# The first block's attention scores without the stack: scores from queries and masked keys directly, weight loads earlier in the queue, row maxima transposed ahead of the second norm

## The chip, the cores and the metric

The kernel runs on one core of a Trainium2 chip. The metric is device time in microseconds, the median of several executions; beside it one execution was taken with the hardware profiler. TensorE multiplies matrices (PE in the profile, PEld its weight loads), VectorE (DVE), ScalarE (ACT) and GpSimd (POOL) work elementwise, and SyncE (SP) issues most transfers. Each engine works through its own list of instructions in order and waits on semaphores for the others.

## The reference

Two layers over `x` (2 x 1024 rows of 256) and a context of 2 x 64 rows of 192. Each of the four steps is a residual on a layer norm of `x`:

```python
x = x + L0_xattn(layernorm(x), ctx)   # 16 heads of 16: softmax(q k^T / 4) v, then relu(out @ W1 + b1) @ W2 + b2
x = x + L0_ffn(layernorm(x))          # 8 experts, top 2: relu(x wi^T + bi + lora_e) wo^T + bo, times a gate
x = x + L1_xattn(layernorm(x), ctx)   # one head of 256: softmax(q k^T) v
x = x + L1_ffn(layernorm(x))          # x weight^T + pooled(x) @ disha
```

## The kernel before, in words

The 2048 rows are 8 blocks of 256 (`NBLK`), each handled as two tiles of 128 rows (`NT`). Numbers that need more than the fast matmul's precision are split into a high and a low part (`_h`, `_l`), and a product is three passes: high by high, low by high, high by low.

`body(a, f, c, h)` is written once for each engine. In step i it does the first attention of block a = i, the experts of block f = i - 1, the last two layers of block c = i - 2, and the first norm, the queries and the row maxima of block h = i + 1. The order on each engine is the order in `body`, written out by hand; nothing is planned by a program. Ahead of the steps stands an opening that makes keys, queries, row scores and values of block 0.

**Scores through a stack.** For scores of 16 heads with 64 keys, one matmul a pair of heads is done: the contraction runs over 112 rows, `SROWS`. Of these, 96 are three stacks of 32 rows (high keys with high queries, high keys with low queries, low keys with high queries), and the last 16 subtract each head's row maximum. The query side (`stack`, `QS`) is filled by 12 transfers a block, `stack_q`: four for each of the three stacks, queued on SP, in block 0 half of them on ScalarE. The key side (`ks`, `KS`) is built once: VectorE's `diagonal` puts keys of two heads into a block diagonal form, `keys_out` writes it to DRAM, and `keys_in` reads it back in the layout of the stack.

**Row maxima.** `a_row_scores` multiplies the high queries with masked keys (`kb`, `KB`: keys repeated 8 times, each copy with one head's rows kept), VectorE's `row_max` takes each head's maximum into `mx`, `a_max_transposes` turns it on TensorE into a bank of PSUM, and ScalarE's `maxima` copies it into the last 16 rows of the stack.

**Attention.** `a_scores(b, d)` makes the scores of four heads in one of the banks `S_(0)`, `S_(1)`; `exps` takes exponentials; from the third of four on, a score waits for the exponential two before it to free its bank. `a_attend` multiplies with the values and sums the weights; VectorE's `attended` takes the reciprocal of the sums and multiplies. ScalarE and GpSimd split the result for the hidden layer.

**Opening and queues.** In the opening VectorE runs the statistics, the low parts, the diagonals (`kd_h`, `kd_l`), the masked keys, the low queries, the two row maxima, the first values (`first_values`, twice), the low half of `w1`, and a copy of the query weights' mean. GpSimd runs the residual's sum `xr`, `indicators` (twice, for the maxima's key side) and the masked keys of the second batch (two operations). SP queues inputs, keys and the stack first, then block 1's input, and behind it the weights that block 0 needs later (`kv1`, `w2`, `ga`, `wi`, `lb`, `wo` and small ones). `filler` matmuls on zeros stand where TensorE waits.

At the end of a step TensorE runs, in this order: the second layer's high products, the transposes of the second norm (`transposes(2, a, ...)`, after ScalarE's normalised tiles), the low products (`f_out`), the transposed maxima of the next block, the gate's product, and the first base products.

Of the kernel before, what the change touches and what calls it, by code (L numbers as in the profile page):

```python
# [5 lines left out]
F32R = mybir.dt.float32r  # L6
# [54 lines left out]
def build(nc, io):  # L61
# [143 lines left out]
    kt1 = temp("kt1", [P, KC * P])  # L205
    CTX, CTXD, WK1, WV1 = 2 * D, 2 * D, 0, 2 * D
# [9 lines left out]
    BANKS = (I_(0), I_(1), S_(0), S_(1))  # L216
    TURN, SCORES, ETS = (T_(0), S_(0)), (T_(1), S_(1)), (ET, ET_END)
# [7 lines left out]
    with block:  # L225
        @block.sync
        def _(sp):
# [52 lines left out]
            keys_out(0, 0)  # L280
            keys_out(1, 0)
            sp.wait_ge(S("kd_out0"), 16)
            keys_in(0, 0, 0)
            keys_in(0, 1, 0)
            sp.wait_ge(S("kd_out1"), 16)
            keys_in(1, 2, 0)
            stack_q(0, 0)
            stack_q(0, 1, (0, 1))
            load_x(1)
            for r in range(3):  # L290
                sp.wait_ge(S(f"qstack{r}"), 16 * GPC)
# [4 lines left out]
            keys_out(0, 1)  # L296
            keys_out(1, 1)
# [5 lines left out]
            sp.wait_ge(S("kd_out0"), 32)  # L303
            keys_in(0, 0, 1)
            keys_in(0, 1, 1)
            sp.wait_ge(S("kd_out1"), 32)
            keys_in(1, 2, 1)
# [15 lines left out]
        def _(pe):  # L323
# [75 lines left out]
            def a_scores(b, d):  # L399

                if d == 0:
                    if b % BPB == 0:
                        pe.wait_ge(S(f"ks{b // BPB}"), 16 * 3)
                        pe.wait_ge(S("ks_ind"), b // BPB + 1)
                    for r in range(3):
                        pe.wait_ge(S(f"qstack{r}"), (b + 1) * 16 * GPC)
                    pe.wait_ge(S("mstack"), (b + 1) * NT)
                if d >= 2:
                    pe.wait_ge(S("ex"), b * DPAIRS + d - 1)
# [3 lines left out]
                last.then_inc(S("sc"), 1)  # L413

# [173 lines left out]
            def query_means():  # L588

                pe.wait_ge(S("consts"), 1)  # L590
                parts = [as32(t["wq"][:, c * D:(c + 1) * D]) for t in (wh, wl) for c in range(KC)]
                for n, part in enumerate(parts):
                    last = mm(I_(1)[:, 0:D], avg[:, 0:1].broadcast_to([P, P]), part, start=n == 0,
# [17 lines left out]
            def constant_row():  # L611

                pe.wait_ge(S("ld_wo"), 16)
                for f in range(NFF):
# [12 lines left out]
            def values1():  # L627
                pe.wait_ge(S("ld_kv1"), 16)
                pe.wait_ge(S("centred"), 2)
# [89 lines left out]
            def body(a, f, c, h):  # L719
# [25 lines left out]
                else:  # L745
# [4 lines left out]
                    if a == 0:  # L750
                        filler(I_(0), 2)
# [5 lines left out]
                    a_scores(a, 3)  # L757
                    if F_:
# [1010 lines left out]
```

## Time and profile before

| what | value |
|---|---|
| median of 3 runs | 321.34 us (321.0 to 322.16) |
| the profiled execution, its own time | 321.65 us |
| its span in the trace | 319.6 us |
| TensorE busy | 308.2 us (96%), 2469 matmuls |
| weight loads busy | 282.1 us (88%) |
| VectorE busy | 234.0 us (73%) |
| ScalarE busy | 169.6 us (53%) |
| GpSimd busy | 160.2 us (50%) |
| TensorE's granted clock, mean | 0.99 of full speed |

The span runs from the first to the last instruction; the execution's own time has what lies around it. Matmuls overlap in the pipeline and their ends are modelled, so a busy TensorE is not one at its peak. In the chain of waits each piece is followed back to what released it, so that its pieces add up without overlap.

### The profile page before, as it was taken

To read this page: it belongs to the slowest core of one execution; us is meant where nothing else is said; L and a number is where in the kernel's file an instruction comes from. 1 tells how busy PE (TensorE), PEld (TensorE's weight loads), DVE (VectorE), ACT (ScalarE), POOL (GpSimd) and SP (SyncE) were. 2 spreads that over 40 slices of the span, in tenths; PEclk is the share of its full clock that TensorE was granted. 3 is DMA by queue.
4 is the path that set the end of the run, shared out by engine and by line. 5 is a ranking of instruction groups with operands and counts; after the bars stand their busy time and mean duration, and the time that the engine had idled before them with its cause. 6 is when DMAs were issued, how large, how long until landed. Compare 5 with 4: busy or idle time off the path is not lost.

```text
span 319.6 us, 6467 instructions
## 1 busy us (share of the span) xinstructions
PE 308.2 (96%) x2469; PEld 282.1 (88%) x2469; DVE 234.0 (73%) x648; ACT 169.6 (53%) x346; POOL 160.2 (50%) x155
## 2 busy tenths in 40 slices
PE   8989999999999999999999999999999999999982
PEld 6758897998989998999989998999899989999961
DVE  3966775967886877867796689678878779356666
ACT  4357655772675347545647367635753574434520
POOL 1664773794065805572286407560557144713561
PEclk9999999999999999999999999999999999999996
DMA  7599730014101340114020422033012200000000
GB/s 256 153 241 371 194 81 2 0 27 95 47 2 19 74 126 0 18 45 121 35 19 17 91 92 15 4 91 109 0 18 61 73 2 2 2 12 23 0 33 33
DMA packets 16861, 20.80 MB, mean 65 GB/s; under 512 B 3104, under 2 KB 12832, under 8 KB 16576
## 3 DMA queue, kind: packets, MB, share of 16 engines
q1 hardware_dynamic: 14800, 16.97, 20.3%
q10 hardware_dynamic: 2032, 3.44, 3.0%
q8 instruction: 19, 0.31, 0.5%
q14 instruction: 10, 0.08, 0.1%
HBM read 11.48 MB, written 2.63 MB: 44 GB/s over the span
## 4 chain that ended last, share of the span: by engine, by line
PE 82%; DVE 7%; ACT 5%; SPq 2%; POOL 1%; DMA 1%; issue 1%; DVEq 0%; POOLq 0%
PE psI L332 14%; PE psI L490 14%; PE psP L341 11%; PE psI L341 10%; PE psS L341 6%; PE psT L332 4%; PE psP L425 3%; PE psS L411 2%; PE psP L426 2%; PE psT L557 2%; PE psT L356 2%; PE psS L388 2%; PE psP L654 1%; PE psS L332 1%; PE psP L678 1%; PE psP L466 1%
## 5 line engine op out<-in xcount | busy, mean ns | idle before, releaser
L1554 POOL TENSOR_TENSOR rs<-ve,mhalf 128x2 f32<-128x2 f32 x30 | 21.9, 729 | 97.7 <-DVE ve L1159 97.7
L1573 POOL TENSOR_TENSOR hid_l<-r,hid_h 128x512 fp32r<-128x512 f32 x32 | 42.2, 1331 | 16.8 <-ACT hid_h L932 16.8
L927 ACT ACTIVATE r<-psI,first 128x256 f32<-128x256 f32 x60 | 25.1, 474 | 19.9 <-PE psI L490 19.9
L490 PE MATMUL psI<-at_h,lb_h 128*128 128x256 f32 x120 | 35.0, 292 | 0.1
L1252 DVE SCALAR_TENSOR_TENSOR r<-psI,nbi,r 128x256 f32<-128x256 f32 x60 | 26.1, 477 | 11.5 <-PE psI L490 11.5
L490 PE MATMUL psI<-at_l,lb_h 128*128 128x256 f32 x120 | 33.8, 282 | 0.0
L490 PE MATMUL psI<-at_h,lb_l 128*128 128x256 f32 x120 | 33.7, 281 | 0.0
L1567 POOL TENSOR_TENSOR hs_l<-hs,hs_h 128x512 fp32r<-128x512 f32 x16 | 20.8, 1305 | 22.0 <-ACT hs_h L912 21.2
L1193 DVE RECIPROCAL rec<-psP 128x256 f32<-128x256 f32 x16 | 28.1, 1754 | 2.7 <-PE psP L426 2.7
L858 ACT ACTIVATE xn<-xmid,nmr,rs 128x256 f32<-128x256 f32 x16 | 8.8, 594 | 38.0 <-POOL nmr L1558 38.0
L896 ACT ACTIVATE ex<-psS 128x512 f32<-128x512 f32 x32 | 18.3, 598 | 17.8 <-PE psS L411 17.7
L490 PEld LDWEIGHTS psI<-at_h,lb_h 128*128 128x128 f32 x120 | 22.6, 188 | 4.0 <-issue 3.6
L332 PE MATMUL psI<-xtf_h,wi_h 128*128 128x256 f32 x120 | 25.9, 298 | 0.0
L332 PE MATMUL psI<-xtf_h,wi_l 128*128 128x256 f32 x120 | 24.0, 282 | 0.0
L332 PE MATMUL psI<-xtf_l,wi_h 128*128 128x256 f32 x120 | 24.0, 281 | 0.0
L890 ACT ACTIVATE stack<-psP 16x1024 fp32r<-16x1024 f32 x16 | 16.2, 1014 | 13.0 <-PE psP L397 12.8
L932 ACT ACTIVATE hid_h<-r 128x512 fp32r<-128x512 f32 x32 | 19.6, 629 | 6.0 <-DVE r L1252 6.0
L490 PEld LDWEIGHTS psI<-at_h,lb_l 128*128 128x128 f32 x120 | 22.6, 189 | 0.0
L490 PEld LDWEIGHTS psI<-at_l,lb_h 128*128 128x128 f32 x120 | 22.6, 188 | 0.0
L332 PEld LDWEIGHTS psI<-xtf_h,wi_h 128*128 128x128 f32 x120 | 18.3, 189 | 2.4 <-issue 2.2
L332 PEld LDWEIGHTS psI<-xtf_h,wi_l 128*128 128x128 f32 x120 | 18.4, 188 | 0.0
L332 PEld LDWEIGHTS psI<-xtf_l,wi_h 128*128 128x128 f32 x120 | 18.4, 188 | 0.0
(274 smaller groups left out, 869.7 us busy)
## 6 DMA issues: line engine op xcount, KB each, us to landing
stack<-qu_h SPq DMA_DIRECT2D x60, 64.0 KB, 2.0
xin<-in_x SPq DMA_DIRECT2D x8, 256.0 KB, 2.9
stack<-qu_l SPq DMA_DIRECT2D x30, 64.0 KB, 2.0
out<-x ACTq DMA_DIRECT2D x7, 256.0 KB, 2.0
xn<-in_xt SPq DMA_DIRECT2D x5, 256.0 KB, 3.0
raw_wi<-in_wi SPq DMA_DIRECT2D x1, 1024.0 KB, 8.5
raw_wo<-in_wo SPq DMA_DIRECT2D x1, 1024.0 KB, 10.9
kv<-in_kv SPq DMA_DIRECT2D x2, 384.0 KB, 5.4
```

The source lines that it names most:

```text
L332: last = mm(out, lhs(a, c), rhs(b, c), start=start and q == 0 and k == 0, stop=stop and q == 2 and k == n - 1, **kw)
L341: last = mm(out, lhs(a, c), rhs(b, c), start=start and (a, b) == pairs[0] and i == 0 and k == 0, stop=stop and k == len(chunks) - 1, skip_ ...
L490: last = mm(bank[:, k * T:(k + 1) * T], (WH, WL)[x]["lb"][:, 0, f * P:(f + 1) * P], AT[y][:, which, :], start=False, stop=q == 2, skip_gro ...
L890: A(QS[3 * PW:SROWS, :, t * P:(t + 1) * P], P_(1)[t * MXW:t * MXW + HEADS, 0:P].unsqueeze(1).broadcast_to([HEADS, PAIRS, P]), ACT.Identity ...
L896: A(EX[:, 2 * d:2 * d + 2, :], S_(d % 2).rearrange("p (k n) -> p k n", k=2), ACT.Exp, scale=SCALE).then_inc(S("ex"), 1)
L927: last = A(R1[:, f, :], bank[:, k * T:(k + 1) * T], ACT.Relu, bias=cols[:, BI + f:BI + f + 1])
L932: A(HH[:, 2 * u:2 * u + 2, :], R1[:, 2 * u:2 * u + 2, :], ACT.Identity).then_inc(S("hidh"), 1)
L1193: V.reciprocal(REC[:, m, :], P_(m)[:, T:2 * T]).then_inc(S("rec"), 1)
L1252: last = V.scalar_tensor_tensor(out=R1[:, f, :], in0=bank[:, k * T:(k + 1) * T], scalar=nbi[:, f:f + 1], in1=R1[:, f, :], op0=MAX, op1=ADD)
L1554: G_.tensor_tensor(rs[:, :], ve[:, :], mhalf[:, :], ALU.pow).then_inc(S(f"ln{j}_rs"), 1)
L1567: G_.tensor_tensor(HS[1][:, two, :], HS32[:, two, :], as32(HS[0][:, two, :]), ALU.subtract).then_inc(S("hsl"), 1)
L1573: G_.tensor_tensor(HL[:, two, :], R1[:, two, :], as32(HH[:, two, :]), ALU.subtract).then_inc(S("hidl"), 1)
```

## The change

In block 0 the first three stacks are no longer used. Instead `opening_scores` multiplies masked keys with queries, in three passes (high by high, high keys by low queries, low keys by high queries), and accumulates into four banks (`OPENING`); the masked low keys `kb_low` are new and made by VectorE. `a_scores` of block 0 then only adds the 16 rows that subtract the maxima. The stack transfers of block 0 leave SP and ScalarE; the diagonals, the key transfers and the copy of the query weights' mean move from the opening into step 0, behind the second `attended`; the loads stand right behind the first inputs. The query means on TensorE move behind block 0's scores; the copy of the maxima in block 0 is split between ScalarE and VectorE; two fillers go. In every step `a_max_transposes` moves ahead of the second norm's transposes.

```diff
...
     kt1 = temp("kt1", [P, KC * P])
+    kb_low = temp("kb_low", [P, KV_B], F32R)
+    KBL = r3(kb_low, KC)
     CTX, CTXD, WK1, WV1 = 2 * D, 2 * D, 0, 2 * D
...
     BANKS = (I_(0), I_(1), S_(0), S_(1))
+    OPENING = (S_(0), S_(1), I_(0), I_(1))
     TURN, SCORES, ETS = (T_(0), S_(0)), (T_(1), S_(1)), (ET, ET_END)
...
             sp.dma_start(vrows[:, :], io["vrows"]).then_inc(S("ld_vrows"), 16)
-            keys_out(0, 0)
-            keys_out(1, 0)
-            sp.wait_ge(S("kd_out0"), 16)
-            keys_in(0, 0, 0)
-            keys_in(0, 1, 0)
-            sp.wait_ge(S("kd_out1"), 16)
-            keys_in(1, 2, 0)
-            stack_q(0, 0)
-            stack_q(0, 1, (0, 1))
             load_x(1)
-            for r in range(3):
-                sp.wait_ge(S(f"qstack{r}"), 16 * GPC)
             sp.dma_start(kv1[:, :], io["kv1"]).then_inc(S("ld_kv1"), 16)
...
             load("wi")
-            keys_out(0, 1)
-            keys_out(1, 1)
             load("lb")
...
             sp.dma_start(GWR[:, :, KEYS:KEYS + D], io["wc"].rearrange("p (c n) -> p c n", c=KC)).then_inc(S("ld_wc"), 16)
-            sp.wait_ge(S("kd_out0"), 32)
-            keys_in(0, 0, 1)
-            keys_in(0, 1, 1)
-            sp.wait_ge(S("kd_out1"), 32)
-            keys_in(1, 2, 1)
+            for b in range(BATCH):
+                keys_out(0, b)
+                keys_out(1, b)
+            sp.wait_ge(S("kd_out0"), 16 * BATCH)
+            sp.wait_ge(S("kd_out1"), 16 * BATCH)
+            for b in range(BATCH):
+                keys_in(0, 0, b)
+                keys_in(0, 1, b)
+                keys_in(1, 2, b)
             for b in range(1, NBLK):
...
                 if d == 0:
+                    if b in (1, BPB):
+                        pe.wait_ge(S(f"ks{b // BPB}"), 16 * 3)
                     if b % BPB == 0:
-                        pe.wait_ge(S(f"ks{b // BPB}"), 16 * 3)
                         pe.wait_ge(S("ks_ind"), b // BPB + 1)
-                    for r in range(3):
-                        pe.wait_ge(S(f"qstack{r}"), (b + 1) * 16 * GPC)
+                    for r in range(3 if b > 0 else 0):
+                        pe.wait_ge(S(f"qstack{r}"), b * 16 * GPC)
                     pe.wait_ge(S("mstack"), (b + 1) * NT)
+                if b == 0:
+                    for k in range(2):
+                        last = mm(OPENING[d][:, k * T:(k + 1) * T], KS[3 * PW:SROWS, 2 * d + k, :],
+                                  QS[3 * PW:SROWS, 2 * d + k, :], start=False, stop=True, skip_group_check=True)
+                    last.then_inc(S("sc"), 1)
+                    return
                 if d >= 2:
...
                 last.then_inc(S("sc"), 1)
+
+            def opening_scores(d):
+
+                if d == 0:
+                    pe.wait_ge(S("ql"), KC)
+                    pe.wait_ge(S("kbl"), 1)
+                pe.wait_ge(S("mx"), 1 if d < 2 else 2)
+                for k in range(2):
+                    m, g = divmod(2 * d + k, GPC)
+                    at = slice(g * P, (g + 1) * P)
+                    for i, (keys, q) in enumerate(((KB, 0), (KB, 1), (KBL, 0))):
+                        mm(OPENING[d][:, k * T:(k + 1) * T], keys[:, m, at], QU[q][:, m, :],
+                           start=k == 0 and i == 0, stop=False, skip_group_check=True)
...
                 pe.wait_ge(S("consts"), 1)
+                pe.wait_ge(S("v0"), 1)
                 parts = [as32(t["wq"][:, c * D:(c + 1) * D]) for t in (wh, wl) for c in range(KC)]
                 for n, part in enumerate(parts):
-                    last = mm(I_(1)[:, 0:D], avg[:, 0:1].broadcast_to([P, P]), part, start=n == 0,
+                    last = mm(T_(0)[:, D:2 * D], avg[:, 0:1].broadcast_to([P, P]), part, start=n == 0,
                               stop=n == len(parts) - 1)
...
                 pe.wait_ge(S("ld_wo"), 16)
+                pe.wait_ge(S("centred"), 2)
                 for f in range(NFF):
...
                 pe.wait_ge(S("ld_kv1"), 16)
-                pe.wait_ge(S("centred"), 2)
                 for b in range(BATCH):
...
                     if a == 0:
-                        filler(I_(0), 2)
+                        a_scores(a, 3)
+                        query_means()
                     a_attend(a, 0)
...
                         f_second(f, 1)
-                    a_scores(a, 3)
                     if F_:
+                        a_scores(a, 3)
                         f_base(f, 2)
...
                     pe.wait_ge(S("z"), (c + 1) * NT)
+                if H_:
+                    a_max_transposes(h)
                 if A_:
...
                     f_out(f, 1, high=False)
-                if H_:
-                    a_max_transposes(h)
                 if A_:
...
             values(T_(0)[:, 0:D], kv0, 0).then_inc(S("v0_ps"), 1)
-            filler(P_(1), 2)
+            opening_scores(0)
+            opening_scores(1)
             a_max_transposes(0)
+            opening_scores(2)
+            opening_scores(3)
             values(T_(1)[:, 0:D], kv0, 1).then_inc(S("v0_ps"), 1)
-            query_means()
             for i in range(NBLK):
...
                 act.wait_ge(S("mxT_ps"), b + 1)
-                for t in range(NT):
+                for t in range(NT if b > 0 else 1):
                     A(QS[3 * PW:SROWS, :, t * P:(t + 1) * P],
...
                 act.wait_ge(S("sc"), b * DPAIRS + d + 1)
-                A(EX[:, 2 * d:2 * d + 2, :], S_(d % 2).rearrange("p (k n) -> p k n", k=2), ACT.Exp,
+                A(EX[:, 2 * d:2 * d + 2, :], (OPENING[d] if b == 0 else S_(d % 2)).rearrange("p (k n) -> p k n", k=2), ACT.Exp,
                   scale=SCALE).then_inc(S("ex"), 1)
...
                 act.dma_start(raw[n][:, :], io[n]).then_inc(S("ld_" + n), 16)
-
-            def stack_q(half, r, g):
-
-                dst = stack[PW * r:PW * r + PW, :].rearrange("p (m g n) -> p m g n", m=KC, g=GPC)[:, :, g, :]
-                act.dma_start(as32(dst), as32(QU[half][PW * g:PW * g + PW, :, :])).then_inc(S(f"qstack{r}"), 16)
...
             queries(0)
-            act.wait_ge(S("qh"), KC)
-            for g in range(GPC):
-                stack_q(0, 2, g)
-            act.wait_ge(S("ql"), KC)
-            for g in (2, 3):
-                stack_q(1, 1, g)
             maxima(0)
...
                     attended(a, 1)
+                if a == 0:
+                    dve.wait_ge(S("centred"), 1)
+                    V.tensor_copy(wqm[:, :], T_(0)[:, D:2 * D]).then_inc(S("centred"), 1)
+                    diagonal(kd_h, kt0_h, "kd_h")
+                    diagonal(kd_l, kt0_l, "kd_l")
                 if f == 0:
...
                                        op0=ADD, op1=SUB).then_inc(S("kt0_l"), 1)
-            diagonal(kd_h, kt0_h, "kd_h")
-            low(1, 0, XTA, T_(1))
-            dve.wait_ge(S("kt0_l"), KC)
-            diagonal(kd_l, kt0_l, "kd_l")
             V.tensor_tensor(r3(kb, BATCH * KC)[:, 0:KC, :].rearrange("p m (h k) -> p m h k", h=8),
...
                             kmask.unsqueeze(1).unsqueeze(3).broadcast_to([P, KC, 8, KEYS]), MULT).then_inc(S("kb0"), 1)
+            low(1, 0, XTA, T_(1))
+            dve.wait_ge(S("kt0_l"), KC)
+            V.tensor_tensor(KBL.rearrange("p m (h k) -> p m h k", h=8),
+                            as32(kt0_l[:, :]).rearrange("p (m b k) -> p m b k", m=KC, b=BATCH)[:, :, 0].unsqueeze(
+                                2).broadcast_to([P, KC, 8, KEYS]),
+                            kmask.unsqueeze(1).unsqueeze(3).broadcast_to([P, KC, 8, KEYS]), MULT).then_inc(S("kbl"), 1)
             V.tensor_scalar(nbi[:, :], cols[:, BI:BI + NFF], -1.0, None, MULT).then_inc(S("nbi"), 1)
...
             row_max(0, 1, psI)
+            dve.wait_ge(S("mxT_ps"), 1)
+            V.tensor_copy(QS[3 * PW:SROWS, :, P:2 * P],
+                          P_(1)[MXW:MXW + HEADS, 0:P].unsqueeze(1).broadcast_to([HEADS, PAIRS, P])).then_inc(
+                S("mstack"), 1)
             dve.wait_ge(S("ld_vrows"), 16)
...
             first_values(1, T_(1)[:, 0:D])
-            dve.wait_ge(S("centred"), 1)
-            V.tensor_copy(wqm[:, :], I_(1)[:, 0:D]).then_inc(S("centred"), 1)
             dve.wait_ge(S("nbi"), 1)
...
             pool.wait_ge(S("xres"), 1)
-            pool.wait_ge(S("kb0"), 1)
+            pool.wait_ge(S("kbl"), 1)
             indicators(0)
```

## Rows read from the trace of the kernel before

**Rows 1.** The page, chain of work that ended last, by engine.
```profile
PE 82%; DVE 7%; ACT 5%; SPq 2%; POOL 1%; DMA 1%; issue 1%; DVEq 0%; POOLq 0%
```

**Rows 2.** Stretches: us, then busy us of each engine, TensorE's clock, DMA.
```profile
116.30:150.50 34.20, 34.20 (x294) 32.30 (x293) 26.33 (x78) 19.14 (x41) 17.09 (x17) 1.00 0.19 45
```

**Rows 3.** Chain of waits, first 62 us: start us, us, what.
```profile
12.81 0.61 SPq L269
...
16.71 2.35 DMA stack<-qu_l
...
19.41 0.49 PE psS L411 x2
...
23.06 1.77 DVE rec L1193
...
26.99 0.44 DVE o L1195
...
48.78 0.47 PE psS L411 x4
```

**Rows 4.** Timeline, first 50 us, all engines: start us, us, engine, line, operation.
```profile
8.13 1.28 POOL L1590 TENSOR_TENSOR xr<-xin,kept 128x512 f32<-128x512 f32 x1 [1.04 <-DMA kept<-in_kept]
...
14.11 1.22 DVE L1189 TENSOR_REDUCE mx<-psI 128x16 f32<-128x1024 f32 x1
...
16.33 1.21 DVE L1476 TENSOR_TENSOR w_l<-raw_w,w_h 128x1024 fp32r<-128x1024 f32 x1
16.38 2.05 ACT L890 ACTIVATE stack<-psP 16x1024 fp32r<-16x1024 f32 x2 [4.30 <-PE psP L397]
16.38 1.03 PE L593 MATMUL psI<-wq_h,avg 128*128 128x256 f32 x4
...
17.25 1.03 PE L593 MATMUL psI<-wq_l,avg 128*128 128x256 f32 x4
...
17.95 2.29 POOL L1691 TENSOR_TENSOR kb<-kt_h,first 128x512 fp32r<-128x512 f32 x2
...
20.30 0.75 DVE L1148 BATCH_NORM_STATS2 st<-xin 128x6 f32<-128x256 f32 x2 [1.56 <-DMA xin<-in_x]
...
21.45 0.16 DVE L1159 TENSOR_SCALAR ve<-mv 128x2 f32<-128x2 f32 x1
...
21.87 0.66 PE L425 MATMUL psP<-ex,v 128*32 128x256 f32 x8
...
29.38 2.40 POOL L1671 TENSOR_TENSOR w_l<-raw_w,w_h 128x1024 fp32r<-128x1024 f32 x1 [0.70 <-ACT w_h L965]
...
33.99 5.79 SPq L260 DMA_DIRECT2D stack<-qu_h  x8
```

**Rows 5.** Chain of waits, 61 to 66 us.
```profile
62.47 1.43 PE psS L341 x12
63.90 0.44 PE psT L356 x4
```

**Rows 6.** Tile v, VectorE: duration in ns, least, median, most.
```profile
L1491 DVE TENSOR_TENSOR v<-v,vrows x2: 426/573/720, 15.7 to 17.9; 128x256 f32<-128x256 f32 x2
```

**Rows 7.** Tile kd_h: durations in ns, and its transfers' landing.
```profile
L1480 DVE TENSOR_TENSOR kd_h<-kt_h,first x2: 413/955/1497, 7.9 to 8.2; 128x256 fp32r<-128x256 f32 x2
...
DMA to landing us min/median/max: 1.7/5.0/8.4
```

**Rows 8.** Chain of waits, 111.5 to 116.4 us.
```profile
111.91 0.66 PE psT L356 x4
...
114.46 0.11 PE psP L397
```

**Rows 9.** Timeline of VectorE, ScalarE and TensorE around 111 us.
```profile
110.42 1.22 DVE L1189 TENSOR_REDUCE mx<-psS 128x16 f32<-128x1024 f32 x1
...
110.97 1.10 ACT L858 ACTIVATE xn<-xmid,nmr,rs 128x256 f32<-128x256 f32 x2 [4.96 <-POOL nmr L1558]
...
111.74 0.82 PE L356 MATMUL psT<-first,xn 128*128 128x128 f32 x4
```

## The prediction

> **What bounds the kernel now.** I read the page first: TensorE makes up 82% of the chain that ended last [rows 1]. Then the stretches by stage: a block in the middle takes 34.20 us and TensorE is busy for all of it [rows 2], so there only what TensorE itself does, or waits inside a group, can be gained. Then the chain of waits over the first 62 us: there TensorE is not the bound. The chain runs through the key and query stacks to 19.06 us (the last stack transfer starts to issue at 16.71 and lands after 2.35 us), through the first scores at 19.41 us, the two reciprocals of VectorE from 23.06 us, their second product at 26.99 us, and from there through ScalarE's in-order queue [rows 3]. So the change can gain in two places: before 23.06 us, where every us off the first reciprocal moves all that follows, and at the transposes of each block.
>
> **The opening, TensorE's side.** The row maxima are untouched: the second starts at 14.11 us, as the first ends, and ends at 15.33 us [rows 4]. Today the transposed maxima and then the stack follow; now the opening scores do. They are 24 matmuls of the shape of the projections, 12 of which take 1.43 us [rows 5]. The first 12 wait for the first maximum: 14.2 to 15.7 us. The transpose of the maxima stands behind them, so it ends near 16.0 us (0.3 us later than if it went first), and its copy is split. ScalarE's half costs half of 2.05 us [rows 4]. VectorE's copy of 16x1024 from PSUM is not shown; below it is bounded by ScalarE's 1.03 us, above by the row maximum that reads as many elements from PSUM, 1.22 us [rows 4]. I take 1.2: it is the same engine. Maxima are stacked at 17.2 us. Meanwhile TensorE runs the other 12 (to 17.3 us) and the second value product, 4 fp32 matmuls like those of the query means, at most 1.03 us [rows 4], to 18.2 us. The 8 short matmuls that subtract the maxima have 16 contraction rows. The trace has no such form; I price them as full ones, 8 x 0.12 = 0.95 us, as one streams as many columns [rows 5]; the lower bound, nothing, gains at most that. Then the query means, which today fill TensorE's wait for the stack, stand on the path: two runs of 4 that start 0.87 us apart [rows 4], about 1.75 us in all. That makes 18.2 + 0.95 + 1.75 = 20.9 us for the first attention product (21.87 us today). Its exponentials are out of the way: the scores have four banks, so no score waits for an exponential, and the first two run while the query means do. From 21.87 us to the reciprocal at 23.06 us passed 1.19 us [rows 3, 4], so TensorE allows the reciprocal at 22.1 us: a gain of 1.0 us.
>
> **The opening, VectorE's side.** VectorE must by then have finished its own queue. After the copy (17.2 us) come the first values (a product of 0.43 us [rows 6] and a sum of as many elements, 0.84 us with what overlaps), the low half of w1 (1.21 us [rows 4]), the second values (0.84 us) and the statistics of block 1, which run from 20.30 to 21.61 us today, 1.31 us [rows 4]. Their input is now asked for ahead of the weights, so they don't wait for it. 17.2 + 0.84 + 1.21 + 0.84 + 1.31 = 21.4 us: without interference TensorE's 22.1 us decides. But GpSimd moves too. Its indicators wait for the low masked keys (two of the 1.21 us class of operations replace the four diagonal ones), so they start some 0.6 us earlier by my working; the two key operations behind them, 2.29 us from 17.95 us today [rows 4], then run from 17.3 to 19.6 us, beside VectorE's product of the first values and its w1. What that costs is read from the diagonals: the first took 413 ns, the second, beside GpSimd's residual sum (8.13 to 9.41 us), 1,497 ns [rows 4, 7]. It ended 0.27 us after that sum: VectorE stood still until GpSimd was done. So the product of the values ends near 18.7 us, w1 waits for the second key operation and ends near 20.6, and 0.84 + 1.31 us behind it the reciprocal can start at 22.7 us. Against this speaks w1 today: beside the indicators, which run until 17.95 us, it took an undisturbed 1.21 us, and one value product 720 instead of 426 ns [rows 4, 6]; if the key operations are as mild, 21.7 us, and TensorE's 22.1 decides. I take 22.65, since the key operations are two-input ones like the residual sum: a gain of 0.4 us, with 1.0 as the upper end. The Trainium skill (SBUF — State Buffer, Who interferes with whom) has a VectorE instruction with two SBUF inputs and a GpSimd instruction that reads SBUF shut each other out, whoever comes first; the slow diagonal agrees, the undisturbed w1 beside the indicators does not. By that rule the reciprocal starts at 22.7 us, by the undisturbed row at 22.1.
>
> The lower end comes from the same effect at 7.9 us: the masked keys (1.2 us) now stand where the diagonals did, just ahead of the residual sum at 8.13 us. If they lose to it, they end at 10.6 us, where the second diagonal ended at 9.7; the low half of the transposed input stands behind them, and the queries move by up to 0.9 us: the gain of 0.4 us becomes a loss of up to 0.5. The first diagonal, which started ahead, kept its 413 ns [rows 7], so I take nothing.
>
> **Loads and stacks.** The loads of weights go from 19 us to about 10 us. No link of the chain is a weight load, so they gain nothing by themselves; they also cover nothing that was open, and no stage before 19 us now waits for a transfer that they could delay, apart from block 1's input, which is queued ahead of them. The 12 stack transfers that leave the opening took SP and ScalarE issue time only. The late part is the diagonals: they now follow the second reciprocal's product (27.0 us after the gain) and a 0.42 us copy, then 4 x 0.41 us [rows 7], perhaps 0.5 us more beside GpSimd. So the last is done at 29.2 us. The key transfers out (four, of which three are left by then) and in (six) follow on SP's queue, ahead of block 1's stack. A key transfer takes 0.61 us to issue [rows 3] and at best 1.7 us to land [rows 7]: 29.2 + 3 x 0.61 + 1.7 + 6 x 0.61 = 36.4 us. Then come 12 stack transfers, of which 8 took 5.79 us [rows 4], 8.7 us, and 2.35 us of landing [rows 3]: 47.4 us. Block 1's scores stand at 48.8 us on the chain [rows 3], 48.4 after the gain: 1.0 us of cover, so I cost it at nothing.
>
> **The transposed maxima, each block.** In the steady blocks the 4 transposes of the second norm take 0.66 us on the chain [rows 8], where the same 4 take 0.44 in a place where their input was long ready [rows 5]: TensorE reaches them at 111.74 us, ScalarE's second normalised tile is out only at 112.07 us [rows 9]. That stall of 0.22 us can hold the maxima's transpose, which costs 0.11 us after the low products today [rows 8]. Its input is there in time, if barely: the second row maximum ends at 111.64 us [rows 9]. So 0.11 us a block, in the six blocks 1 to 6 (the other five look the same within 0.03 us; in block 1 TensorE idles ahead of the transposes as well): 0.66 us. Block 0 is led by VectorE there and gains nothing. The bounds are nothing (the maximum comes too late and the transpose delays the second norm by as much) and 0.7 us.
>
> **Sum.** 0.4 + 0.66 = 1.06 us. The profiled execution took 321.65 us by its own time (the table has its span beside it), 0.31 us over the median of 321.34; taken from the median it is 320.3 us. About 0.5%, 1.6 us, is what a measurement of this kernel can tell from no change.
>
> **Rivals.**
> - No interference on VectorE: the reciprocal starts at 22.1 us, the gains are 1.0 + 0.66 = 1.7 us, and the time is 319.7 us; if the small score matmuls or the query means are cheaper still, 319.2. For it speaks the undisturbed w1, against it the slow diagonal.
> - The transpose moved ahead gains nothing: the maximum's margin of 0.1 us is used up by the signal from VectorE, or TensorE gives the 0.11 us back at the next wait. Then only the opening counts: 320.9 us.
> - The masked keys lose to the residual sum at 8.1 us: -0.5 + 0.66, 321.2 us.
> - The other side: block 1's stack comes too late. The last diagonal meets GpSimd's low half of w2, 2.40 us at 29.38 us today [rows 4], about 28.9 after the change. If it starts just behind it, it ends at 31.6 us instead of 29.2, and the stack lands at 49.8 us, 1.0 us after the scores start today; less the blocks' 0.66, 321.7 us. If the key transfers are also slow (5.0 us to landing in place of 1.7, the median of a calm and a crowded one [rows 7]), it lands at 53.1, and the time is 325.0 us. It decides from a stack that lands after 48.4 us; against it speaks that the loads are over by then.
> - That the scores don't come earlier at all is excluded: nothing that they wait for lies behind a transfer.
>
> **Chances.** The forecast 55% (own range 319.9 to 320.8), no interference 17%, no gain per block 10%, lost start 6%, late stack 12% (half of it, with slow key transfers, ends slower). The first rival's lower half and a little of the forecast pass the line at 319.73: faster 0.2; slower 0.06; the same 0.74. Leaving out the late stack's worse half and the fastest ends, the range is 319.2 to 321.9 us.
>
> **What would show it.** In the profile after: the first scores' subtraction at 18.2 us; the first reciprocal at 22.1 to 22.7 us, and the w1 low half and value product of VectorE stretched beside GpSimd's keys; the diagonals at 27 to 29 us; block 1's stack landed before its scores; no idle time of TensorE at the moved transpose, and blocks of 34.09 us. The prediction is wrong if TensorE waits at block 1's scores for the stack, if the reciprocal starts at 23 us or later, or if the blocks keep their 34.20 us.

## The result, and the profile after

The changed kernel takes 320.92 us (median of 20 runs, 320.22 to 321.87), the kernel before beside it 321.61 us (20 runs). The ratio is 0.9972, with a 95% interval of 0.9961 to 0.9984: 0.3% faster, within the 0.5% that the prediction calls no change. Forecast were 320.3 us, from 319.2 to 321.9. The profiled execution took 320.74 us, 0.91 less than the profiled one before.

The page and one stretch in the middle, as [rows 1, 2]: TensorE still makes up 82% of the chain, VectorE 6% instead of 7, and a block takes 34.09 us.

```profile
span 318.7 us, 6483 instructions
...
PE 307.6 (97%) x2485; PEld 282.8 (89%) x2485; DVE 237.8 (75%) x650; ACT 169.1 (53%) x345; POOL 161.3 (51%) x155
...
PE 82%; DVE 6%; ACT 5%; DMA 3%; POOL 1%; issue 1%; ACTq 0%; POOLq 0%
```

```profile
115.46:149.55 34.09, 34.09 (x294) 32.29 (x294) 26.34 (x78) 19.26 (x40) 17.09 (x17) 1.00 0.22 48
```

The chain of waits of after, first 50 us (start us, us, what), answers to [rows 3]. No stack transfer is on it any more. From 16.1 us on it is VectorE's own queue: the copy of the maxima (the 1.22 us called issue), the value product, the low half of `w1`, the statistics. It begins with a load that the chain of before doesn't have: `w1` lands at 10.27 us, ScalarE's high half of it follows, and the queries behind that in ScalarE's queue start 4.26 us after `nmr` ended, where a trace without that wait (the changed kernel guarded, below) has 4.10.

```profile
1.66 8.62 DMA raw_w<-in_w
...
10.30 1.06 ACT w_h L978
11.36 0.74 ACT qu_h L903 x2
...
14.31 1.65 PE psS L426 x12
...
16.14 1.22 issue
...
18.24 1.98 DVE w_l L1488
...
21.33 0.75 DVE st L1155 x2
...
22.62 1.67 DVE rec L1200
...
48.13 0.47 PE psS L412 x4
```

The timeline of after (start us, us, engine, line, operation), as [rows 4]. The first six rows are the first norm and the masked keys, which the experiments come back to: `rs` and `nmr` are two small operations of GpSimd, a power and a product behind it, and ScalarE's normalised input waits for `nmr`; `wq_l` is VectorE's low half of the query weights, `kb` the masked keys, `xr` GpSimd's residual sum, `kb_low` the masked low keys. The other rows are the opening scores' last steps. `w_l` on VectorE takes 2.07 us beside GpSimd's two key operations, 1.21 before. The reciprocal starts at 22.53 us instead of 23.06.

```profile
6.01 0.71 POOL L1570 TENSOR_TENSOR rs<-ve,mhalf 128x2 f32<-128x2 f32 x1 [5.57 <-DVE ve L1166]
6.05 0.69 DVE L1488 TENSOR_TENSOR wq_l<-raw_wq,wq_h 128x512 fp32r<-128x512 f32 x1 [0.19 <-ACT wq_h L978]
...
6.80 0.20 POOL L1574 TENSOR_TENSOR nmr<-nm,rs 128x2 f32<-128x2 f32 x1
...
7.58 1.22 DVE L1531 TENSOR_TENSOR kb<-kt_h,first 128x1024 fp32r<-128x1024 f32 x1
...
9.80 1.30 POOL L1606 TENSOR_TENSOR xr<-xin,kept 128x512 f32<-128x512 f32 x1 [2.80 <-DMA kept<-in_kept]
...
9.88 2.29 DVE L1537 TENSOR_TENSOR kb_low<-kt_l,first 128x1024 fp32r<-128x1024 f32 x1
...
16.11 1.22 DVE L1546 CAST stack<-psP 16x1024 fp32r<-16x1024 f32 x1 [0.81 <-PE psP L391]
...
17.82 0.43 DVE L1503 TENSOR_TENSOR v<-v,vrows 128x256 f32<-128x256 f32 x1
18.04 3.08 POOL L1707 TENSOR_TENSOR kb<-kt_h,first 128x512 fp32r<-128x512 f32 x2
18.16 2.07 DVE L1488 TENSOR_TENSOR w_l<-raw_w,w_h 128x1024 fp32r<-128x1024 f32 x1
...
18.27 0.74 PE L405 MATMUL psS<-stack,ks 16*128 16x256 f32 x4
...
19.41 1.13 PE L608 MATMUL psT<-wq_h,avg 128*128 128x256 f32 x4
...
21.33 0.66 PE L439 MATMUL psP<-ex,v 128*32 128x256 f32 x8
```

The diagonals (`kd_h`, durations in ns, then landing) now run at 27 us, as [rows 7], and block 1's stack issues on SP from 35.80 to 43.83 us, as the last of [rows 4]; its scores, above at 48.13 us, wait for nothing.

```profile
L1492 DVE TENSOR_TENSOR kd_h<-kt_h,first x2: 415/690/965, 27.1 to 27.4; 128x256 fp32r<-128x256 f32 x2
...
DMA to landing us min/median/max: 1.7/1.8/1.8
```

```profile
35.80 5.46 SPq L263 DMA_DIRECT2D stack<-qu_h  x8
41.31 2.52 SPq L263 DMA_DIRECT2D stack<-qu_l  x4
```

The chain at the end of a block, as [rows 8], and the timeline of the same place, as [rows 9]. The maxima's transpose stands ahead of the second norm's, which take 0.54 us instead of 0.66. TensorE reaches the maxima 0.10 us after the second maximum ended (109.67 + 1.22 = 110.89 us), so it doesn't wait for it.

```profile
145.24 0.11 PE psP L391
145.35 0.54 PE psT L350 x4
```

```profile
109.67 1.22 DVE L1196 TENSOR_REDUCE mx<-psS 128x16 f32<-128x1024 f32 x1
...
110.99 0.27 PE L391 MATMUL psP<-first,mx 128*64 128x128 f32 x1
...
111.10 0.70 PE L350 MATMUL psT<-first,xn 128*128 128x128 f32 x4
```

The start of VectorE's last operation moved from 316.61 to 315.25 us, 1.36 us; of it the execution kept 0.91, since the last store ended 2.55 us after its issue instead of 2.1.

### The profile page after: what moved, and what is told of

Read it like the earlier page. It is cut to its first block, busy times and chain, and to the rows that moved or that the text cites. A ratio compares the mean times of both kernels' runs of the same rounds, so it can differ in the third digit from the quotient of the medians.

```text
span 318.7 us, 6483 instructions
## 1 busy us (share of the span) xinstructions
PE 307.6 (97%) x2485; PEld 282.8 (89%) x2485; DVE 237.8 (75%) x650; ACT 169.1 (53%) x345; POOL 161.3 (51%) x155
## 4 chain that ended last, share of the span: by engine, by line
PE 82%; DVE 6%; ACT 5%; DMA 3%; POOL 1%; issue 1%; ACTq 0%; POOLq 0%
PE psI L326 14%; PE psI L504 14%; PE psP L335 11%; PE psI L335 10%; PE psS L335 6%; PE psT L326 4%; DMA raw_w<-in_w 3%; PE psP L439 2%; PE psS L412 2%; PE psT L571 2%; PE psS L382 2%; PE psP L440 2%; PE psT L350 2%; PE psP L669 1%; PE psS L326 1%
## 5 line engine op out<-in xcount | busy, mean ns | idle before, releaser
L1583 POOL TENSOR_TENSOR hs_l<-hs,hs_h 128x512 fp32r<-128x512 f32 x16 | 21.0, 1312 | 21.7 <-ACT hs_h L930 20.9
L914 ACT ACTIVATE ex<-psS 128x512 f32<-128x512 f32 x30 | 17.1, 599 | 17.5 <-PE psS L412 15.8
L326 PEld LDWEIGHTS psI<-xtf_h,wi_h 128*128 128x128 f32 x120 | 18.2, 189 | 2.4 <-issue 2.2
L1196 DVE TENSOR_REDUCE mx<-psS 128x16 f32<-128x1024 f32 x15 | 18.2, 1216 | 0.0
```

The source lines that it names most:

```text
L326: last = mm(out, lhs(a, c), rhs(b, c), start=start and q == 0 and k == 0, stop=stop and q == 2 and k == n - 1, **kw)
L914: A(EX[:, 2 * d:2 * d + 2, :], (OPENING[d] if b == 0 else S_(d % 2)).rearrange("p (k n) -> p k n", k=2), ACT.Exp, scale=SCALE).then_inc(S( ...
L1196: V.reduce_max(MX[:, t, :], ps[:, :].rearrange("p (h k) -> p h k", h=HEADS), AX.X).then_inc(S("mx"), 1)
L1583: G_.tensor_tensor(HS[1][:, two, :], HS32[:, two, :], as32(HS[0][:, two, :]), ALU.subtract).then_inc(S("hsl"), 1)
```

## The experiments

The kernels ran in three sets of four, each set on one chip beside runs of the kernel before: 321.62 us (23 runs) in the first, 321.89 us (29) in the second, 321.98 us (34) in the third. Ratios are to the kernel before of the same set.

### The moved transpose alone, and the opening alone

The first is the kernel before with only this moved; the second is the changed kernel with only this put back.

```diff
+                if H_:
+                    a_max_transposes(h)
                 if A_:
                     transposes(2, a, T_(1))
...
-                if H_:
-                    a_max_transposes(h)
```

> The kernel before with one edit: the row maxima are transposed ahead of the second norm. Theory (the transpose fits into a stall of 0.22 us that TensorE has in each of blocks 1 to 6): blocks of 34.09 us in place of 34.20, the first 45.9 us unchanged, the time 0.66 us under the kernel before, ratio 0.998. Rival (all of the gain is the opening's, the transpose is given back at the next wait): blocks of 34.20 us, ratio 1.000.

Measured: 320.94 us (8 runs), 0.9971 [0.9961, 0.9982]. The first base product of block 0 stays (46.00 us, 45.93 before), the blocks take 34.06 to 34.13 us, and VectorE's last operation starts at 315.81 us, 0.80 earlier than before. The moved transpose gives 0.13 us a block, and by itself the whole gain of the change.

> The changed kernel with the transposed maxima put back behind the second norm's low products. Theory: the first base product of block 0 at 45.3 us as in the changed kernel (0.6 us earlier than before), blocks of 34.20 us, so the time is 0.6 us under the kernel before and 0.66 us over the changed one, ratio 0.998. Rival (the opening gives nothing that lasts, the gain is the transpose's): ratio 1.000.

Measured: 322.48 us (12 runs, 321.37 to 323.23), 1.0025 [1.0011, 1.0038]: slower than before, where one theory had a gain and the other no change. Both fell. The trace shows why: `nmr`, GpSimd's product of the first norm, 0.20 us in after, takes 1.10 us here, the opening scores start at 15.65 instead of 14.31 us, and the reciprocal at 23.87. From there a new theory: the masked keys, which now start at 7.3 us on VectorE, hold up GpSimd in the first norm in some executions.

### The changed kernel itself again, and a guard

No edit in the first. The second is the opening alone with one wait more ahead of the masked keys:

```diff
+            dve.wait_ge(S("ln1_nmr"), 1)
             V.tensor_tensor(r3(kb, BATCH * KC)[:, 0:KC, :].rearrange("p m (h k) -> p m h k", h=8),
```

> The changed kernel itself, beside the others on the same chip. The run with the opening alone took 322.48 us where the changed one less the blocks' gain would be 321.7, and its trace has GpSimd's first norm stretched: its power by VectorE's low half of the query weights (1.25 in place of 0.71 us), and its next product by VectorE's masked keys (1.10 in place of 0.20 us). Theory (a collision that falls either way by some hundredths of a us, so that the changed kernel has it in some executions too): single times spread over 1.2 us or more, and a profile that shows either 0.20 us and a first reciprocal near 22.5, or 1.10 and one near 23.9. Rival (the order of the later instructions, not chance, made the run before slow): every time within 0.8 us, median 320.9.

Measured: 321.89 us (12 runs), 0.9983 [0.9966, 1.0000]. The times fall into two groups: five from 320.45 to 321.05 us, seven from 321.89 to 322.39, with nothing in between. The 20 runs of the result, beside a kernel before that was 0.28 us lower, show no such gap: at most their highest three (321.68 to 321.87 us) could belong to a second group. So its share differs from set to set. The profiled execution is one of the second (322.15 us). Its timeline at the first norm:

```profile
6.22 1.26 POOL L1570 TENSOR_TENSOR rs<-ve,mhalf 128x2 f32<-128x2 f32 x1 [5.78 <-DVE ve L1166]
6.23 0.69 DVE L1488 TENSOR_TENSOR wq_l<-raw_wq,wq_h 128x512 fp32r<-128x512 f32 x1 [0.15 <-ACT wq_h L978]
...
7.37 1.22 DVE L1531 TENSOR_TENSOR kb<-kt_h,first 128x1024 fp32r<-128x1024 f32 x1
7.56 1.07 POOL L1574 TENSOR_TENSOR nmr<-nm,rs 128x2 f32<-128x2 f32 x1
...
8.67 1.09 ACT L876 ACTIVATE xn<-xin,nmr,rs 128x256 f32<-128x256 f32 x2 [1.86 <-POOL nmr L1574]
```

Two delays in a row. `rs` (two elements a partition) takes 1.26 us instead of 0.71: it and `wq_l` start within 0.01 us, and it ends 0.56 us after `wq_l`. That puts `nmr` behind the start of the masked keys, and it ends 0.04 us after them, at 8.63 us instead of 7.00. The normalised input follows at once, and the reciprocal starts at 23.99 us, 1.46 us later than in the profiled execution of the result, which was 1.41 us faster. In that one `rs` started 0.04 us ahead of `wq_l`, kept its 0.71 us, and `nmr` was done before the masked keys began.

> The kernel with the opening alone, and one wait more: VectorE's masked keys wait until GpSimd has finished the first norm. Theory (the masked keys stall the norm's product by their own 1.2 us): the product takes 0.20 us in the profile, the first reciprocal comes at 23.1 us at the latest, and the median falls by 0.5 to 1.2 us, to 321.3 to 322.0, with a smaller spread. Rival (the stretch is not what made it slow): median stays at 322.3 to 322.6, ratio 1.002.

Measured: 321.89 us (12 runs, 321.29 to 322.60), 0.9996 [0.9982, 1.0009]. The loss is gone, and the opening alone is worth nothing that can be measured. Its profiled execution has the first delay (`rs` 1.22 us), but not the second:

```profile
7.53 0.20 POOL L1575 TENSOR_TENSOR nmr<-nm,rs 128x2 f32<-128x2 f32 x1
7.75 1.23 DVE L1532 TENSOR_TENSOR kb<-kt_h,first 128x1024 fp32r<-128x1024 f32 x1 [0.31 <-POOL nmr L1575]
```

Its opening scores start at 14.86 us and its reciprocal at 23.09 us, as before the change: the first delay alone takes the whole gain of the opening. The kernel before doesn't feel this delay: with the transpose alone moved its `rs` took 1.22 us too, and the reciprocal started at 23.18.

### What bounds the opening: GpSimd's keys, the query means, or both

The first moves GpSimd's two key operations of the second batch out of the opening into step 0; the second also puts the query means on TensorE behind block 1's transposes, in place of a filler; the third moves the query means alone. All are edits of the changed kernel.

```diff
+                if a == 0:
+                    second_keys(0)
...
                     attended_low(a, 0)
+                    if a == 0:
+                        second_keys(1)
...
-            for m in range(KC):
-                last = G_.tensor_tensor(
...
```

```diff
                         a_scores(a, 3)
-                        query_means()
...
                     transposes(1, h, T_(1))
-                    filler(I_(0), 3)
+                    query_means()
```

> The changed kernel with GpSimd's two masked key operations of the second batch moved from the opening into gaps of step 0 (behind the first scale and behind the first low half of the attention). Theory (VectorE stands still beside them): the low half of w1 falls from 2.07 to 1.21 us and the second value product from 0.81 to 0.43 us, VectorE is free for the first reciprocal near 21.3 us in place of 22.5; but TensorE's attention product, behind the query means, ends near 22.4 us, so the reciprocal moves by 0.1 to 0.2 us only, ratio to the kernel before 0.9968. Rival (VectorE's port is no matter, w1 is slow for another reason): w1 stays at 2 us, and the time stays that of the changed kernel, ratio 0.9972. Second rival (VectorE alone set the start): the reciprocal at 21.4 us and 1.1 us gained, ratio 0.994.

> The kernel of the run before it, and the query means moved from ahead of the first attention product to where two runs of zeros stood behind block 1's transposes; VectorE copies them after the diagonals. Theory (two bounds, VectorE's queue and TensorE's query means, end within 0.2 us of each other, so that only taking both away pays): attention at 20.0 us, reciprocal near 21.4 us, 1.1 us under the changed kernel, ratio to the kernel before 0.994. Rival (another wait takes their place, such as GpSimd's scale or block 1's queries): less than 0.4 us under the changed kernel, ratio 0.996 or more.

> The changed kernel with the query means alone moved behind block 1's transposes, GpSimd's keys left in the opening. Theory (two bounds close to each other): TensorE's attention starts near 20.0 us, but VectorE, stretched beside GpSimd's keys, is free only near 22.5, so the reciprocal and the time stay as in the changed kernel within 0.3 us, ratio 0.997. Rival (the query means alone were the bound, and GpSimd's keys had no part in the 1.4 us that both edits together gave): ratio 0.9935.

> The fastest kernel so far (keys and query means moved) with the same one wait ahead of the masked keys. Theory: where the collision doesn't fall the wait costs nothing, so the median is 319.4 us or up to 0.3 lower, ratio 0.993, and no execution above 320.2. Rival (the wait delays the masked keys onto the path): 0.3 us or more slower than without it, ratio 0.9945 or more.

The last of the four is the second with the guard of the section before. Measured:

| kernel | us (runs) | ratio [95%] | w1's low half, us | reciprocal, us | first opening score to reciprocal, us |
|---|---|---|---|---|---|
| changed | 320.92 (20) | 0.9972 [0.9961, 0.9984] | 2.07 | 22.53 | 8.22 |
| keys moved | 320.88 (10) | 0.9976 [0.9966, 0.9986] | 1.22 | 22.18 | 8.21 |
| means moved | 321.75 (12) | 0.9980 [0.9960, 1.0001] | 2.06 | 23.62 | 8.06 |
| both moved | 319.47 (6) | 0.9934 [0.9922, 0.9946] | 1.22 | 21.24 | 6.99 |
| both, guarded | 319.71 (6) | 0.9931 [0.9908, 0.9954] | 1.22 | 21.17 | 6.99 |

The last column takes out where the opening scores start (14.31, 13.97, 15.56, 14.25 and 14.18 us), which the first norm and, in the first and the fourth, the landing of `w1` set, not these edits. Moving either alone changes it by 0.01 and 0.16 us, both together by 1.23. VectorE's queue beside GpSimd's keys and TensorE's queue with the query means end within 0.2 us of each other, so the first alone frees nothing: with the keys moved the chain goes through the query means (the 8 matmuls `psT L608`, 1.92 us), with the means moved through `w_l`. "Both moved" is the fastest kernel of the study, 0.66% under the kernel before. The chain of it, where VectorE now runs without a stall:

```profile
18.18 1.14 DVE w_l L1487
...
20.03 0.76 DVE st L1154 x2
...
21.34 1.67 DVE rec L1199
```

The means alone at 321.75 us have both delays of the first norm in their profiled execution (`rs` 1.18, `nmr` 1.15 us), and their times spread from 320.37 to 322.28; the changed kernel itself had 321.89 us in the same set. The guard on the best kernel costs nothing that can be told (0.9931 and 0.9934), but one of its six runs, 320.58 us, lies above the 320.2 that its theory allowed.

### The guard on the changed kernel, and the late transfers

All three have the guard. The second lets SP wait for block 1's maxima before it queues block 1's stack; the third lets SP wait for the first finished score before the weight loads, which puts them at 19.2 to 24.3 us, where they were before the change as well.

```diff
                 keys_in(1, 2, b)
+            sp.wait_ge(S("mx"), 2 * NT)
             for b in range(1, NBLK):
```

```diff
             load_x(1)
+            sp.wait_ge(S("sc"), 1)
             sp.dma_start(kv1[:, :], io["kv1"]).then_inc(S("ld_kv1"), 16)
```

> The changed kernel with one wait more: VectorE's masked keys wait until GpSimd has finished the first norm. Theory (in some half of its executions the masked keys stall that norm's product, which splits the times of the changed kernel into two groups 1.2 us apart): the slow group goes, median near 321.0 us beside a before of 321.9, ratio 0.997, spread under 1.2 us, and a profile with 0.20 us for the product. Rival (two groups for another reason, such as the landing of the first transfers): a spread of 1.8 us as without the wait, ratio 0.9983.

Measured: 321.21 us (12 runs), 0.9973 [0.9951, 0.9995]. Nine runs lie from 320.60 to 321.29 us, three from 322.31 to 322.62; the kernel before had eight of 34 above 323 us in this set. So three instead of seven of twelve are in a second group; this doesn't show that the guard made the difference, nor that the group is gone. The profiled execution, 320.60 us, has the masked keys stretched instead, this time behind GpSimd's residual sum, which had started 0.28 us earlier:

```profile
7.11 1.27 POOL L1607 TENSOR_TENSOR xr<-xin,kept 128x512 f32<-128x512 f32 x1
...
7.39 2.07 DVE L1532 TENSOR_TENSOR kb<-kt_h,first 128x1024 fp32r<-128x1024 f32 x1
```

It costs nothing at the end: the next low part follows at 9.44 us, and the opening scores start at 14.29 us as in after.

> The kernel of the run before it, with SP waiting for block 1's second row maximum ahead of block 1's stack transfers, which moves them some 3.9 us later (39.7 in place of 35.8 us) and leaves the work as it is. Theory (the stack has about 2 us of cover at block 1's scores): the scores wait for the stack some 2 us, ratio to the kernel before 1.002 to 1.004, so 1.5 to 2.2 us over the run without it. Rival (the scores wait for something else, the cover is larger): less than 0.5 us over it.

Measured: 322.31 us (12 runs), 1.0005 [0.9988, 1.0021], 1.1 us over the guarded kernel. The stack issued 4.3 us later (until 47.89 instead of 43.61 us), and TensorE waits 0.90 us for it. Its scores start 1.60 us after the last issue ends, so without the delay there were 48.11 - 43.61 - 1.60 = 2.9 us of cover, more than the theory's 2. The cost lies between what the two theories had. In the profiled execution another 0.49 us are in the opening (reciprocal at 22.99 instead of 22.50 us), which this edit doesn't touch.

> The guarded changed kernel with the weight loads put back to about where they stood: SP waits for block 0's first scores (18.7 us) ahead of them, behind block 1's input. Theory A (the loads moved up gain nothing by themselves, as the prediction had it): within 0.4 us of the run without it. Theory B (they clear the way for the key transfers, which now come later and share the queue): the key transfers land after 5 to 8 us in place of 1.9, block 1's stack lands after its scores want it, and the time is 1.5 to 4 us longer, ratio to the kernel before 1.002 or more.

Measured: 322.81 us (12 runs; 322.79 without the one of 327.01 us, which the ratio leaves out), 1.0024 [1.0005, 1.0043], 1.6 us over the guarded kernel. The key transfers that follow the loads on SP's queue now take 4.8 to 5.2 us to land instead of 1.7 to 1.8. SP's timeline, and the chain at block 1's scores:

```profile
30.52 0.49 SPq L268 DMA_DIRECT2D dr_kdl<-kd_l  x1
35.48 1.30 SPq L272 DMA_DIRECT2D ks<-dr_kdh  x2
...
40.18 5.38 SPq L263 DMA_DIRECT2D stack<-qu_h  x8
```

```profile
48.70 1.01 issue
49.71 0.71 PE psS L413 x4
```

The stack ends issuing at 48.11 us and TensorE stands for 1.01 us. Another 0.6 us of this execution are in the opening (reciprocal at 23.10 instead of 22.50 us). Most of it isn't the moved loads' doing: the normalised input is 0.43 us late already at 7.62 us, before SP comes to the new wait (9.6 us). So of the 1.6 us only the 1.0 at the scores is shown to be the loads'.

### A second guard

The best kernel with the guard, and VectorE's low part of the query weights made to wait for `rs` as well, so that neither delay of the first norm can happen.

```diff
             norm_stats(1, 0, XIN)
+            dve.wait_ge(S("ln1_rs"), 1)
             low_weights("wq")
```

> The fastest kernel (GpSimd's keys and the query means moved, masked keys behind the norm) with a second wait: VectorE's low half of the query weights waits until GpSimd's power of the first norm is done. Theory (whichever starts first stalls the other, and GpSimd's side is on the path): the power takes 0.71 us in every profile, where it took 0.71 to 1.26; median 319.3 us or less beside a before of 321.9, ratio 0.992, spread under 1 us. Rival (VectorE's later low half comes on the path itself): 0.3 us or more slower than without, ratio 0.994 or more.

Measured: 320.35 us (11 runs), 0.9948 [0.9930, 0.9966], 0.6 us more than with one guard, with intervals that overlap. `rs` keeps its 0.71 us, but `wq_l` now starts at 7.36 us, and `nmr` behind it takes 0.70:

```profile
7.36 0.69 DVE L1487 TENSOR_TENSOR wq_l<-raw_wq,wq_h 128x512 fp32r<-128x512 f32 x1 [0.89 <-POOL rs L1571]
7.41 0.70 POOL L1575 TENSOR_TENSOR nmr<-nm,rs 128x2 f32<-128x2 f32 x1
```

The delay was moved by one instruction, not removed. It accounts for 0.5 us of the profiled execution; that one's reciprocal starts 1.05 us later than with one guard (22.22 and 21.17 us), but `rs` itself starts 0.56 us later, its input having landed later.

## Why the prediction was right, and where it failed

**The moved transpose.** The mechanism is as forecast, the size a little larger: 0.13 us a block and 0.80 us in all (the trace with this alone), where 0.11 and 0.66 were priced. The whole 0.22 us of stall is not filled: the four transposes still take 0.54 us, 0.10 more than where nothing holds them [rows 5].

**The opening without a collision at the norm.** The sum came out, its split did not in the profiled execution. The reciprocal starts at 22.53 us where 22.65 was forecast, and VectorE does stand still beside GpSimd's keys. But GpSimd started them at 18.04 us, not at 17.3: the low masked keys, for which its indicators wait, took 2.29 us beside the residual sum. So the first value product kept its 0.43 us, `w1` stood behind the first key operation and not the second, and the second value product behind the second (0.81 us). In the guarded changed kernel's trace, where the residual sum comes early, the split is the forecast one: the keys start at 17.13 us, the first value product takes 0.65 us, `w1` ends at 20.44 us, and the reciprocal starts at 22.50. TensorE's side was priced too low. The copy of the maxima (1.22 us for 1.2) was met; TensorE was at the short matmuls at 18.27 us (18.2), but at the attention product at 21.33, not 20.9: the eight short ones took 1.14 us up to the query means (priced 0.95), the means 1.92 (priced 1.75). With the 1.12 us from there to the reciprocal (21.06 to 22.18 us, keys moved) its bound was 22.45 us, not 22.1, within 0.1 us of VectorE's by chance, and the rival without interference could not have given its 319.7 us: with GpSimd's keys out of the way the stretch from the opening scores to the reciprocal stayed at 8.21 us.

**The step that failed: "I take nothing" for the masked keys, and with it the start of the opening scores.** The sum takes that start as given ("The row maxima are untouched"). The prediction saw that the masked keys now stand at the first norm's place, but it looked only at what they might lose to the residual sum, and gave that 6% and a loss of up to 0.5 us. Where they do lose to it (2.07 us in the guarded trace), it costs nothing. The runs show the roles turned round: the masked keys keep their 1.22 us and hold up GpSimd's `nmr`, on which the whole opening hangs. What decides is who starts first in a pair just ahead, `rs` and `wq_l`, which start within some hundredths of a microsecond, in the kernel before too (6.11 and 6.16 us). There a loss of `rs` is harmless: the reciprocal moved by 0.12 us (the transpose alone). With the stack gone from the chain it no longer is: of the two guarded traces the one with this delay has its opening scores at 14.86 us, the one without at 14.29, and the 0.57 us are as much as the opening had gained. In the changed kernel the two delays together start the opening scores 1.3 to 1.5 us later (15.65 and 15.78 us), and the gain of 0.5 us at the reciprocal becomes a loss of 0.8 to 0.9: by its own test ("the reciprocal starts at 23 us or later") the prediction is wrong in those executions, seven of twelve in the repeat if their times tell it. Over many executions the opening is worth about nothing (0.9996 guarded, 1.0025 without the guard), and the 0.4 us that the sum had for it is the larger part of the 0.62 us by which the forecast was too low. Another 0.27 is the kernel before, 321.61 us over 20 runs where the sum started from 321.34 over three; the transposes gave 0.14 back. That the time lies in the stated range is in part luck: the upper end was set for a late stack, the same kernel's repeat took 321.89 us, just inside it, and seven of its twelve runs lie from there to 322.39.

The Trainium skill (SBUF — State Buffer, Who interferes with whom) says that a VectorE instruction with two SBUF inputs and a GpSimd instruction that reads SBUF exclude each other, the later one blocked until the first is done. The pairs above agree: `nmr` ended 0.04 us after the masked keys, the masked keys took 2.07 us behind `xr`, `w1` 2.07 behind the first key operation. The undisturbed `w1` beside the indicators [rows 4] stays the exception. That the rule would bite on an operation of two elements a partition, because the engine next to it has a long one running, is what was to be seen at 7 us and was not.

**Loads and stacks.** "They gain nothing by themselves" holds for the opening's scores, but misses what they do for the keys: the same change moves the key transfers to 28 us, and there they land in 1.8 us only because the loads are gone. With the loads late again they take about 5 us, block 1's stack is late and costs 1.0 us. That is the late-stack rival with another cause than the one it named, and it would have decided without the loads' move. The cover, priced at 1.0 us, is 2.7 to 2.9: the 12 stack transfers took 8.0 us to issue, not 8.7, the key transfers ended at 35.75 us and not at 36.4, and the stack's last transfer was landed within 1.60 us, not 2.35.

## What to carry to other kernels

When an operation on VectorE is moved, list every GpSimd operation that starts within its new span, the tiny ones on a critical chain first, and price both orders of each pair: starts that differ by a few hundredths of a microsecond go either way from run to run. A gain at a place with two queues ending close together shows only when both are shortened; here 0.0 and 0.2 us each and 1.2 us together. And an edit that is free by itself (the loads) can be what pays for another one of the same change.

## What the runs showed of the hardware that was not expected

- A GpSimd operation on 128x2 elements took 0.20 us alone and 0.70 to 1.15 us behind a VectorE operation with two SBUF inputs; one of 0.71 us took 1.18 to 1.26. Of the pair `rs` and `wq_l` the start decided in all thirteen traces without the second guard: in eight `rs` started 0.02 us or more ahead (6.06 and 6.08; 5.84 and 5.87) and kept its 0.71 us; in five it started 0.01 us ahead (6.22 and 6.23), together or behind, and took 1.18 to 1.26.
- The same kernel ran in two groups of times, 0.84 us apart at the nearest, and a trace of the slower one (322.15 us) has `nmr` at 1.07 us, a trace of the earlier set at 320.74 us has it at 0.20. That this alone makes the groups is not shown, as the guard left three of twelve runs high.
- The residual sum started anywhere from 7.1 to 9.8 us in kernels with the same queue ahead of it, waiting for its input's transfer in some; what sets that transfer's landing stays open.
- Matmuls of 16 contraction rows and 256 columns went through at 4 in 0.47 us (the last four, in the chain with the keys moved), the pace of those with 128 (12 in 1.43 us).
